# Four layers in one program: attentions of eight values a head with 32 stacked rows per head, keys padded by GpSimd

### What is the reference?

```python
# layer 0 (layer 2 is the same without the mask, with its own scale and biases)
qkv = (x @ Wqkv).reshape(b, t, 3, H, hd).transpose(2, 0, 3, 1, 4)   # H 16, hd 8, t 512, b 2
q, k, v = (qkv[0], qkv[1], qkv[2])
scores = jnp.einsum('bhqd,bhkd->bhqk', q, k) * scale
scores = jnp.where(causal, scores, -jnp.inf)
attn = jax.nn.softmax(scores, axis=-1)
out = jnp.einsum('bhqk,bhkd->bhqd', attn, v)
```

### What does the change do?

Projections for the first group are also made with weights replicated to 32 rows a head, so that its stack (hi, lo or hi, hi or lo, eight rows of padding) is built in SBUF without a transfer. The other groups' stacks are stored to DRAM in the new layout and loaded into tiles that hold all eight groups. For the maxima each head uses its own 24 rows of these tiles as a matmul of 24 rows; no masked keys are needed. For the scores GpSimd writes keys that are zero outside one head. The work is in 16 units of two heads; an exponential takes two heads at a time. The maxima enter the queries by a matmul that accumulates on the queries themselves. All loops are unrolled. In the last attention the tiles of the third ring place, two PSUM banks and two waits change, the turned maxima have 128 rows, and the weights' split comes first in its round.

```diff
             def pe_direct(self, pe):
+                pe.wait_ge(rep_made, 6 * self.n + 6)
+                for i in range(2):
+                    nc.tensor.matmul(ps[:, i, :], w_rep[:, self.n, i, :, :, :].rearrange("p j q d -> p (j q d)"), xm[:, 0, :],
+                                     start=True, stop=True).then_inc(self.dir_ps.sem, 1)
...
-                last = nc.tensor.matmul(dst, q_max[:, s, t * P:(t + 1) * P], k_head[0:96, s, j, 0:seen[t]],
-                                        start=True, stop=not causal)
+                rows = slice(VW * j, VW * j + 3 * DH)
+                last = nc.tensor.matmul(dst, q_st[rows, i, t * P:(t + 1) * P], k_st[rows, i, 0:self.seen[t]],
+                                        start=True, stop=not self.causal)
...
-                for t in range(KT):
-                    last = nc.tensor.transpose(ps[0:VW, 6, t * P:(t + 1) * P], neg_max[:, s, t, :], ident[:, :])
+                nc.tensor.matmul(ps[half, 6, :], ident16[:, half], q_st[:, i, :], start=True, stop=False)
+                for t in range(KT):
+                    last = nc.tensor.matmul(ps[half, 6, t * P:(t + 1) * P], neg_max[:, u % 2, t, :], ident_max[:, :],
+                                            start=False, stop=(t == KT - 1))
...
-                    last = nc.tensor.matmul(dst, k_head[:, s, j, k * P:(k + 1) * P], q_exp[:, s, T - width[k]:T],
-                                            start=True, stop=not causal)
+                    for h in range(2):
+                        j = 2 * p + h
+                        dst = ps[:, 2 + 2 * (m % 2) + h, off:off + self.width[k]]
+                        last = nc.tensor.matmul(dst, k_pad[:, i % 2, j, k * P:(k + 1) * P], q_exp[:, i % 2, T - self.width[k]:T],
+                                                start=True, stop=not self.causal)
...
-                nc.vector.tensor_scalar(k_head[:, s, j, :], k_stack[:, s, :], headmask[:, j:j + 1], None,
-                                        ALU.mult).then_inc(k_made, 1)
...
+            def pool(self, pool):
+                pool.wait_ge(const_made, 1)
+                if self.layer == 0:
+                    pool.wait_ge(w_bulk, 16 * len(weights))
+                    replicate_pool(1, w_qkv2[:, 0, 0:GH * DH], w_qkv2[:, 1, 0:GH * DH])
+                for i in range(NGRP):
...
+                    for j in range(GH):
+                        last = nc.gpsimd.tensor_scalar(k_pad[:, i % 2, j, :], k_st[:, i, :], headmask[:, j:j + 1], None, ALU.mult)
...
-                for dst, kind, rows in ((k_stack[0:96, s, :], 1, 96), (q_max[:, s, :], 0, 96)):
-                    src = scratch[layer][kind].rearrange("a (i r) t -> i a r t", r=VW)[i]
-                    sp.dma_start(dst, src).then_inc(loaded[s], 16)
...
+                self.proj.wait_stored(sp, 0)
+                load(0, 0, 1, 2)
+                load(1, 0, 2, NG)
+                self.proj.sp_store(sp, 1)
+                self.proj.wait_stored(sp, 1)
+                load(2, 1, 0, 1)
+                load(3, 1, 1, NG)
...
         def act3_body(act, u):
+            if u % NB == 0 and u + 2 < UNITS:
+                act3_weights(act, u // NB + 1)
             act3_exp(act, u, 0)
             if u:
                 act3_sum_hi(act, u - 1)
-            if u % NB == 0 and u + 2 < UNITS:
-                act3_weights(act, u // NB + 1)
...
         def dve3_body(dve, u):
+            if u % NB == 0 and project:
+                dve3_weights(dve, u // NB + 1)
             if ahead:
                 dve3_maxima(dve, u + 1, 0)
             if u:
                 dve3_sum_lo(dve, u - 1)
-            if u % NB == 0 and project:
-                dve3_weights(dve, u // NB + 1)
```

More of the change, by code:

```diff
@@ L107, in build_program @@
         w_pair = sb("w_pair", [P, 3, P])
+        w_rep = sb("w_rep", [P, 2, 2, GH, 4, DH])
+        rep_b = sb("rep_b", [P, 2, 2])
+        rep_cb = sb("rep_cb", [P, 2, 2])
         vec_rows = sb("vec_rows", [NCOL, D])
@@ L542, in dve, with __init__, at @@
                         behind(dve, b)
+        class Line:
+            def __init__(self, sem, base):
+                self.sem, self.base = sem, base
+            def at(self, n):
+                return self.sem, self.base + n
+        dir_sems = [sem("dir_ps"), sem("dir_hi"), sem("dir_ready")]
+        qk_sems = [sem("qk_ps"), sem("hi_ready"), sem("lo_ready")]
+        v_sems = [sem("v_ps"), sem("v_ready")]
+        stored_sems = [sem(f"stored{b}") for b in range(NB)]
+        loaded_sems = [sem(f"loaded{n}") for n in range(4)]
+        group_sems = [sem("v_made"), sem("pv_done"), sem("out_free")]
+        max_sems = [sem("max_ps"), sem("max_taken")]
+        turn_sems = [sem("max_turned"), sem("max_in"), sem("k_made")]
+        exp_sems = [sem("score_ps"), sem("exp_done")]
         class Projections:
@@ L548, in __init__ @@
                 self.layer, self.norm, self.w, self.bias = layer, norm, (wq, wk, wv), (bq, bk)
[L549 to L563, removed]
@@ L575, in dve @@
[L575 to L588, removed]
@@ new lines, in pe_keys, with pe_values @@
+            def pe_keys(self, pe, b, i):
+                pe.wait_ge(ln_out, self.norm.count(b))
+                nc.tensor.matmul(ps[:, self.qk_bank[b][i], :], self.w[i], xm[:, b, :], start=True, stop=True).then_inc(self.qk_ps.sem, 1)
+            def pe_values(self, pe, b):
+                for k in range(KT):
+                    last = nc.tensor.matmul(ps[:, self.v_bank[b], k * P:(k + 1) * P], xm[:, b, k * P:(k + 1) * P], self.w[2],
+                                            start=True, stop=True)
+                last.then_inc(self.v_ps.sem, 1)
@@ new lines, in act_direct, with act @@
+            def act_direct(self, act):
+                act.wait_ge(rep_ready, 6)
+                if self.n:
+                    act.wait_ge(mods_done, 6)
+                for i in range(2):
+                    act.wait_ge(*self.dir_ps.at(i + 1))
+                    nc.scalar.activation(split0[:, i, :], ps[:, i, :], ACT.Identity, scale=part_col[:, i:i + 1],
+                                         bias=rep_cb[:, self.n, i:i + 1]).then_inc(self.dir_hi.sem, 1)
+            def act(self, act, b):
+                for i, hi in enumerate((q_hi, k_hi)):
+                    act.wait_ge(*self.qk_ps.at(2 * b + i + 1))
+                    nc.scalar.activation(hi[:, b, :], ps[:, self.qk_bank[b][i], :], ACT.Identity,
+                                         bias=self.bias[i]).then_inc(self.hi_ready.sem, 1)
+                act.wait_ge(*self.v_ps.at(b + 1))
+                nc.scalar.copy(v_all[:, b, :, :, :].rearrange("p g k n -> p k g n"),
+                               ps[:, self.v_bank[b], :].rearrange("p (k g n) -> p k g n", k=KT, g=NG)).then_inc(self.v_ready.sem, 1)
@@ new lines, in dve_direct, with dve @@
+            def dve_direct(self, dve):
+                for i, st in enumerate((q_st, k_st)):
+                    dve.wait_ge(*self.dir_hi.at(i + 1))
+                    nc.vector.scalar_tensor_tensor(out=st[:, 0, :], in0=ps[:, i, :], scalar=rep_b[:, self.n, i:i + 1],
+                                                   in1=split0[:, i, :], op0=ALU.add, op1=ALU.subtract).then_inc(self.dir_ready.sem, 1)
+            def dve(self, dve, b):
+                for i, (hi, lo) in enumerate(((q_hi, q_lo), (k_hi, k_lo))):
+                    dve.wait_ge(*self.hi_ready.at(2 * b + i + 1))
+                    nc.vector.scalar_tensor_tensor(out=lo[:, b, :], in0=ps[:, self.qk_bank[b][i], :], scalar=self.bias[i],
+                                                   in1=hi[:, b, :], op0=ALU.add, op1=ALU.subtract).then_inc(self.lo_ready.sem, 1)
@@ new lines, in sp_store @@
+            def sp_store(self, sp, b):
+                for i, parts in enumerate(((q_hi, q_lo, q_hi), (k_hi, k_hi, k_lo))):
+                    sp.wait_ge(*self.hi_ready.at(2 * b + i + 1))
+                    sp.wait_ge(*self.lo_ready.at(2 * b + i + 1))
+                    for part, tile in enumerate(parts):
+                        sp.dma_start(stacked[self.layer][i, b, :, part, :, :], tile[:, b, :]).then_inc(self.stored[b].sem, 16)
+            def wait_stored(self, sp, b):
+                sp.wait_ge(*self.stored[b].at(16 * 6))
@@ new lines, in build_program, with __init__, load_of, pe_max @@
+        class Attention8:
+            def __init__(self, layer, causal, scale, proj):
+                self.layer, self.causal, self.scale, self.proj = layer, causal, scale, proj
+                self.width = [T - P * k for k in range(KT)] if causal else [T] * KT
+                self.start = [sum(self.width[:k]) for k in range(KT)]
+                self.seen = [P * (t + 1) for t in range(KT)] if causal else [T] * KT
+                self.batches = [(0,), (1,), (2, 3)] if causal else [(0,), (1,), (2,), (3,)]
+                self.ne = len(self.batches)
+                self.units = 2 * NGRP
+                n = proj.n
+                self.loaded = [Line(t, 32 * n) for t in loaded_sems]
```

(228 more changed lines are left out.)

426 lines of the change are left out of this document (140 added, 286 removed).

### What did one profiled run look like?

The page is one execution under the profiler, slowest core; times in us unless marked ns, Lnnn a source line. Parts: engine busy times, 40 slices in busy tenths (PEclk is TensorE's granted clock), DMA queues, the critical chain, the costliest instruction groups (busy, mean ns, idle before and its releaser), DMA issues.

```text
span 636.4 us, 8767 instructions
## 1 busy us (share of the span) xinstructions
PE 561.4 (88%) x3112; PEld 208.4 (33%) x3112; DVE 377.2 (59%) x613; ACT 329.5 (52%) x447; POOL 157.7 (25%) x115
## 2 busy tenths in 40 slices
PE   5888989989997779999997949988989898899997
PEld 3544444423342222222222322322323232332233
DVE  6575766324543788788802174777776876765120
ACT  3245555654415246666673635646556565566234
POOL 9200000210000000000110204546554465554400
PEclk9789999999998879999998987989999999999999
DMA  6721000000000220000000000000000000000001
GB/s 204 221 79 38 19 21 23 2 0 1 0 0 1 80 69 21 30 24 19 19 1 12 1 0 13 1 12 6 10 12 1 13 1 13 0 2 1 0 2 33
DMA packets 16148, 16.00 MB, mean 25 GB/s; under 512 B 1747, under 2 KB 14852, under 8 KB 16116
## 3 DMA queue, kind: packets, MB, share of 16 engines
q1 hardware_dynamic: 13508, 10.26, 5.1%
q0 software_dynamic: 1120, 3.61, 1.9%
q10 hardware_dynamic: 1488, 1.70, 0.8%
HBM read 10.91 MB, written 3.67 MB: 23 GB/s over the span
## 4 chain that ended last, share of the span: by engine, by line
PE 61%; DVE 19%; DMA 9%; ACT 4%; SPq 4%; issue 2%; DVEq 0%; ACTq 0%
DMA q_max<-split 8%; PE ps L1173 8%; DVE neg_max L1308 6%; PE ps L679 5%; PE ps L1159 5%; DVE neg_max L732 4%; PE ps L666 4%; PE ps L640 4%; PE ps L1099 4%; PE ps L501 3%; PE ps L1132 3%; DVE k_stack L1286 2%; PE ps L1219 2%; PE ps L496 2%; PE ps L974 2%
## 5 line engine op out<-in xcount | busy, mean ns | idle before, releaser
L732 DVE TENSOR_REDUCE neg_max<-ps 128x1 f32<-128x512 f32 (+3 forms) x256 | 137.0, 583 | 20.5 <-PE ps L643 12.6
L748 ACT ACTIVATE big<-ps 128x1024 f32<-128x1024 f32 (+2 forms) x128 | 107.0, 864 | 66.0 <-PE ps L669 34.8
L640 PE MATMUL ps<-k_head,q_max 96*128 96x512 f16 (+3 forms) x256 | 86.0, 369 | 22.3 <-DVE neg_max L732 12.0
L1308 DVE TENSOR_REDUCE neg_max<-ps 128x2 bf16<-128x1024 f32 x64 | 78.3, 1228 | 44.0 <-PE ps L1132 44.0
L1249 ACT ACTIVATE big<-ps 128x1024 f32<-128x1024 f32 x64 | 65.4, 1022 | 56.2 <-PE ps L1162 56.2
L1349 POOL TENSOR_TENSOR hid<-hid,big 128x1024 f32<-128x1024 f32 x32 | 76.0, 2374 | 14.4 <-ACT big L1249 11.0
L798 POOL COPY v_pad<-v_all 128x128 f32 (+1 forms) x16 | 4.6, 292 | 264.1 <-PE ps L679 191.1
L666 PE MATMUL ps<-q_exp,k_head 128*128 128x512 f16 (+3 forms) x256 | 68.9, 347 | 0.7 <-ACT big L748 0.5
L1173 PE MATMUL ps<-big,w_ada 128*64 128x512 f32 x256 | 68.9, 617 | 0.0
L1349 POOL TENSOR_TENSOR hid<-big 128x1024 f32<-128x1024 f32 x16 | 40.4, 2523 | 102.5 <-ACT big L1249 102.5
L679 PE MATMUL ps<-big,v_pad 128*32 128x512 f32 (+3 forms) x512 | 56.7, 523 | 0.3 <-ACT big L748 0.3
(11 more groups left out here) (206 smaller groups left out, 874.8 us busy)
## 6 DMA issues: line engine op xcount, KB each, us to landing
w_pair<-in_L_cond_W_qkv SPq DMA_DIRECT2D x8, 192.0 KB, 2.8
q_exp<-split SPq DMA_DIRECT2D x14, 96.0 KB
k_stack<-split SPq DMA_DIRECT2D x12, 96.0 KB
q_max<-split SPq DMA_DIRECT2D x12, 96.0 KB
split<-q_hi SPq DMA_DIRECT2D x8, 128.0 KB, 1.8
split<-k_hi SPq DMA_DIRECT2D x8, 128.0 KB, 1.8
w_up<-in_L_cond_W POOLq DMA_DIRECT2D x3, 256.0 KB, 4.5
w_down<-in_L_cond_W POOLq DMA_DIRECT2D x3, 256.0 KB, 5.4
```

Source lines behind the costliest of these rows:

```text
L640: last = nc.tensor.matmul(dst, q_max[:, s, t * P:(t + 1) * P], k_head[0:96, s, j, 0:seen[t]], start=True, stop=not causal)
L732: nc.vector.tensor_reduce(neg_max[:, s, t, DH * j:DH * j + 1], ps[:, max_bank(n, first), 0:seen[t]], AX_X, ALU.max, negate=True).then_inc( ...
L748: nc.scalar.activation(probs[:, s, j, at:at + n], src, ACT.Exp, scale=scale).then_inc(exp_done, 1)
L1308: nc.vector.tensor_reduce(neg_max3[:, u % 2, t, :, 0], ps[:, bank:bank + 2, :], AX_X, ALU.max, negate=True).then_inc(max3_taken, 1)
```

### What were the times without the change?

| | before |
|---|---|
| time, median of 3 | 636.05 us (635.77 to 641.82) |
| profiled execution: time / span | 638.58 us / 636.4 us |
| busy: TensorE, VectorE, ScalarE, GpSimd | 561.4, 377.2, 329.5, 157.7 us |
| causal attention: projections begin; outputs of its last group end | 15.1; 127.3 us |
| full attention: the same | 206.4; 333.8 us |
| 70 to 100 us: TensorE, VectorE, ScalarE busy | 26.81, 19.14, 15.91 us of 30 |
| causal attention, VectorE: 16 maxima of the first group (line 732) | 6.59 us |
| last attention, residual of the weights (line 1286): count, mean; idle ahead in all | 8, 2175 ns; 16.0 us |

### Did it help?

The kernel now needs 6.0% more time.

| | before | after |
|---|---|---|
| median | 636.08 us | 673.93 us (668.08 to 677.23) |
| ratio | | 1.060, 95% interval 1.055 to 1.065 |
| profiled execution: time / span | 638.58 / 636.4 us | 670.64 / 668.8 us |
| causal attention: first projection to its MLP's long run of up projections | 126.6 us | 174.5 us |
| full attention: the same | 145.1 us | 150.3 us |

The kernel is 6% slower. The three stages add up: 47.9 + 5.2 - 20.2 = 32.9 us, the spans differ by 32.4.

The account below looks back on a forecast made before the run. VectorE was to bound the full attention, TensorE the causal one. Savings of 14 and 3 us (full), 12 (causal) and 3 (last attention) made 32 us: 604 us, 8 times in 10 between 584 and 621.

Parts of the forecast that it names:

- its sum on TensorE: Causal attention: TensorE, busy 26.8 of 30 us, less maxima side by side, allows 10.4 us a group; 12 us saved.
- 10.9 us of maxima, with some waiting 11.6 us a group: Full attention: without maskings on VectorE the period falls 1.7 us a group, 14 us over eight groups.
- The price of the maxima: Full attention: 16 maxima of 683 ns on VectorE, 10.9 us a group.
- The step on the start of this stage: Full attention: the first group no longer goes through a transfer, saving another 3 us.
- The start of the causal attention: Causal attention: no gain at its start, because GpSimd waits for all weights before it masks the first keys.
- GpSimd: Both attentions of eight values a head: four maskings of 1562 ns, 6.2 us a group, inside both periods, off the path.
- The side on which the time did end, slower: GpSimd maskings of about 3.4 us set both attentions at 13.6 us a group, about 649 us; slower by over 1%: 0.04.
- The last attention: Last attention: moving the weight split ahead of the maxima may save 3 us.

### Why was the prediction wrong?

The prediction was 604 us, 32 us faster; the kernel took 673.93 us, 38 us slower.

**The main cause is the height of the matmuls for the maxima,** the rows that they sum over. They had 96 rows and now have 24, in a stream whose other matmuls have 128. With all 128 rows and nothing else altered, the changed kernel took 629.68 us, 44 us less, and was then 1.5% faster (0.7 to 2.2) than the kernel before, at 639.54 us beside it. With the maxima of the kernel before cut to 32 rows and nothing else, that kernel took 671.29 us instead of 639.54; its causal attention became 21.1 us longer, its full one 7.0. Each change of height delays the next matmul by about 0.10 us at the 2.4 GHz level (a maximum and its mask start 0.12 us apart with equal heights, 0.21 with unequal ones); 96 rows beside 128 showed no delay. The Trainium skill's page "TensorEngine Tiling (Array Packing)", section "Tiling Modes", says that changing the tiling mode, not just the tile, drains the engine. This case's traces agree that a change costs time, 0.10 us; that a drain fills it they do not show.

**The step that failed in the causal attention** was its sum on TensorE: busy 26.8 of 30 us, less what two heads side by side save, so 10.4 us a group (four heads of one batch element). It priced the rows side by side as a gain and put the changes of height at nothing. But in the causal attention a mask, a matmul of 128 rows, follows each maximum, so nothing ran side by side and a group got 32 changes of height. A group took 14.4 us at full clock, 12.5 with full heights. With both masks moved behind the two maxima, which halves the changes, a group took 13.0 us and the kernel 648.35.

**The clock was not in the prediction.** Over the causal attention (35 to 174 us) the granted clock was 0.77, with stretches at 0.50, which is 1.2 GHz; with full heights it was 1.00 from 56 us on. Of the 32.4 us by which full heights shorten that stage, the period explains 8 x 1.9 = 15 us; the other 17, an estimate from these rows, go with the clock. The page "TensorE: Matmul & The Clock Gate" of the Trainium skill, in "Part 1: The HAM clock gate", says that the gate follows how busy the engine has been. The busy time of the profile does not show that here: it says 6.00 of 6 us in stretches at 0.50. Whether the gaps or the fewer rows lower the clock stays open; that the clock goes with the heights is shown in both kernels.

**In the full attention** the step "10.9 us of maxima, with some waiting 11.6 us a group" failed, in its waiting. The group took 14.2 us, before 13.3. The price of the maxima was right (686 ns), but 0.7 us of waiting had been allowed and VectorE waited 4.3 us a group for TensorE (12.8 us in 43). The work goes in units of two heads, two a group. By the chain of waits a unit of 7.1 us is 5.7 us of TensorE's matmuls and 1.3 us of two maxima on VectorE, the first of the next unit, whose banks in PSUM TensorE needs for its third and fourth. With full heights the group also took 14.2 us: per unit the maxima then took 1.79 us on the chain instead of 1.68, since two heads no longer ran side by side, and the scores 1.94 instead of 2.05. What the heights cost there, the heads side by side gave back. The step on the start of this stage, 3 us because the first group no longer goes through a transfer, was of the right kind: up to the first output the gain was 3.8 us at a clock of 0.80, and 8.0 with full heights.

**The start of the causal attention** was to gain nothing because GpSimd waits for the weights. It did wait, until 30.5 us, and the first scores came at 34.6 us, before at 36.7. But the first output came 13.7 us later than before, counted from the first projection, and with full heights still 5.7 us later, with a clock of 0.50 from 32 to 50 us. Those 5.7 us are the first part of the 15.5 us by which this stage stays longer than before with full heights; 4.9 came over the next five groups, at 12.5 us a group where the kernel before took 11.5, and 4.8 over the last two. What causes these parts was not tried.

**GpSimd** was right: a masking takes 1561 ns, forecast 1562 from an operation on f32, and stays off the path but for that start. The side on which the time did end, slower, was foreseen with GpSimd as its reason, and that reason was wrong.

**The last attention** was mis-sized: 3 us forecast for moving the weight split ahead of the maxima, 20.2 measured. With the split put back the stage took 15.7 us more. At its old place the split stood on VectorE between two maxima that TensorE waited for and took 2.7 us in six of eight cases, each beside an operation of GpSimd; at the new place it took 0.55 us. The mean of 2175 ns in the profile before mixes the two.

### What carries over to other kernels?

A shorter contraction cost no less time on TensorE by itself here (0.21 us from maximum to mask with 24 rows, 0.10 of it the gap, against 0.12 with 128), and each change between short and full-height matmuls costs a gap: before rows are cut, count the changes of height a loop, and put matmuls of one height next to each other. After such a change read the granted clock by stage and the starts of the matmuls, for the busy time hides both. When a loop is cut into smaller units, count how often one engine's tail stands alone: here 1.3 us of VectorE's maxima lay on the chain twice a group. And where the mean of an instruction is far above its shortest, look at what the other engines do beside the long ones.

### What did the runs show of the hardware that was not expected?

- Heights: 0.10 us for each change between 32 or 24 rows and 128, seen in both kernels, and none between 96 and 128. Behind two maxima of 24 rows on neighbouring rows and in different banks (256 columns) the next matmul started after 0.22 us, behind a single one after 0.21.
- The clock: a stream with these gaps ran at 0.50 for long stretches (68 to 80 us among them), though the profile calls the engine busy throughout; the same program with 128 rows ran at 1.00 from 56 us on.
- GpSimd takes as long for 128x512 f16 as for f32, 1561 and 1562 ns.
- A VectorE operation on two tiles, 128x384, took 0.55 us with GpSimd idle and 2.72 us when it began 0.2 us after a GpSimd operation of 2.52 us; read from the traces, not tried alone.
